# Graph, picks and gathers in a new order: picks one tile ahead, graph heads overlapped, the edge mask added in PSUM

## The edit

The plan of rounds becomes a list of items: `graph` (all four heads of a tile, in four buffers of their own), `step`, `end`, `own`. Only graph tile 0 and four pick-only steps stand ahead of the first gathers. Graph tile 1 is a `graph` item beside tile 0's gathers; the picks run one tile ahead of the gathers (two before). In round n = 1 to 15 the 16 pairs lie two beside `own`, two or three in a step, three in the round's `end`; rounds 1 to 4 hold a fifth graph head. Graph tiles from 2 on are counted by heads. In a head, TensorE now adds the edge mask in PSUM (identity matmul, bf16, then the row of dst), ScalarE makes the leaky part from PSUM, VectorE adds and takes the maximum in one instruction, and the weighted sum multiplies by the head's own 32 columns instead of all 128. In the start, W and the src/dst vectors are multiplied in one pass of 136 columns.

```diff
     return [4] * (blocks // 4) + ([blocks % 4] if blocks % 4 else [])
-def plan_rounds(tiles):
-    def half(first):
-        return [dict(fetch=[first + 2 * s, first + 2 * s + 1, None], turn=[[], [first // 2 + s]]) for s in range(4)]
-    idle = [dict(fetch=[None] * 3, turn=[[], []])] * 4
-    plan = [
-        dict(g=0, k=None, steps=idle, beside=[], q=None, d=None),
-        dict(g=1, k=0, steps=idle, beside=[], q=None, d=None),
-        dict(g=2, k=1, steps=half(0), beside=[], q=None, d=None),
-        dict(g=3, k=2, steps=half(8), beside=[], q=0, d=None),
-    ]
+def plan_steps(tiles):
+    items, pending, count = [], [], dict(pair=0, kept=0, heads=0, met=0)
+    def add(kind, fetch, turn_at, **what):
+        item = dict(kind=kind, fetch=[], turn={}, kept=count["kept"], heads=count["heads"], met=count["met"], **what)
+        for place, wanted in enumerate(fetch):
+            if place in turn_at:
+                item["turn"][place] = list(pending)
+                count["kept"] += len(pending)
+                pending.clear()
+            item["fetch"].append(count["pair"] if wanted else None)
+            if wanted:
+                count["pair"] += 1
+                if count["pair"] % 2 == 0:
+                    pending.append(count["pair"] // 2 - 1)
+        assert len(pending) <= 2
+        items.append(item)
+    def graph(g, fetch):
+        add("graph", fetch, (1, 3), g=g)
+        count["heads"] += 4
+        add("end", [0, 0, 0], (1,), g=g, k=None)
+    def step(fetch, g=None, k=None, q=None, s=0, end=(0, 0, 0)):
+        add("step", fetch, (1, 2), g=g, k=k, q=q, s=s)
+        count["heads"] += g is not None
+        count["met"] += 2 if q else 0
+        g_end = g // 4 if g is not None and g % 4 == 3 else None
+        k_end = k // 4 if k is not None and k % 4 == 3 else None
+        if g_end is not None or k_end is not None or any(end):
+            add("end", end, (1,), g=g_end, k=k_end)
+    def own(d, fetch):
+        add("own", fetch, (0, 1), d=d)
+    graph(0, [0, 0, 0, 0, 0])
+    for s in range(4):
+        step([0, 0, 0], k=s)
+    graph(1, [1, 1, 1, 1, 1])
+    for s in range(4):
+        step([1, 0, 1], g=8 + s, k=4 + s, q=0, s=s, end=[1, 1, 1] if s == 3 else (0, 0, 0))
+    g = 12
     for n in range(1, tiles):
-        first, group = 16 * n, 8 * n
-        turns = [[[group + 1], [group + 2]], [[group + 3], []], [[group + 4], [group + 5]], [[group + 6], []]]
-        plan.append(dict(g=n + 3 if n + 3 < tiles else None, k=n + 2 if n + 2 < tiles else None,
-                         steps=[dict(fetch=[first + 4 + 3 * s + i for i in range(3)], turn=turns[s]) for s in range(4)],
-                         beside=[first + i for i in range(4)], q=n, d=n - 1))
-    plan.append(dict(g=None, k=None, steps=None, beside=[None] * 4, q=None, d=tiles - 1))
-    return plan
+        own(n - 1, [1, 1])
+        extra = 1 <= n <= 4
+        counts = [[1, 0, 1], [1, 1, 0], [1, 1, 0], [1, 1, 1]] if extra else [[1, 0, 1], [1, 1, 1], [1, 1, 1], [1, 1, 1]]
+        if extra:
+            step([1, 0, 1], g=g)
+            g += 1
+        for s in range(4):
+            k = 4 * (n + 1) + s
+            step(counts[s], g=g if g < 4 * tiles else None, k=k if k < 4 * tiles else None, q=n, s=s,
+                 end=[1, 1, 1] if s == 3 else (0, 0, 0))
+            g += 1
+        assert count["pair"] == 16 * (n + 1)
+    own(tiles - 1, [0, 0])
+    return items
...
+            def show_head(m):
+                pe.wait_ge(hide_ready, m // STEPS + 1)
+                for c in range(CH):
+                    cols = slice(c * 512, (c + 1) * 512)
+                    pe.matmul(wide[:, cols], identb[:, :], edge_hide[:, cols], start=True, stop=False)
+                    mm = pe.matmul(wide[:, cols], sel_head[:, m % STEPS, :], dst3[:, cols], start=False, stop=True)
+                mm.then_inc(dst_shown, 1)
+            def sum_head(m, probs):
+                s = m % STEPS
+                pe.wait_ge(gat_exp, m + 1)
+                after(pe, gat_out, m)
+                turn_and_sum(probs, [4] * CH, gat_turned, gat_copied, m * CH,
+                             lambda b: h_all[:, b * P + s * GD:b * P + (s + 1) * GD],
+                             acc[:, 2 * P + s * GD:2 * P + (s + 1) * GD]).then_inc(gat_summed, 1)
+            def graph(it):
+                first = STEPS * it["g"]
+                kept = it["kept"]
+                for s in range(STEPS):
+                    after(pe, dst_used, first + s)
+                    show_head(first + s)
+                    if s == 1:
+                        fetch(it["fetch"][0])
+                for s in range(STEPS):
+                    turn_groups(it["turn"].get(s + 1, []))
+                    kept += len(it["turn"].get(s + 1, []))
+                    fetch(it["fetch"][s + 1])
+                    after(pe, rows_out, kept)
+                    sum_head(first + s, fast_dst[s])
...
+            def end(it):
+                g, k = it["g"], it["k"]
                 if k is not None:
                     pe.wait_ge(codes_ready, k + 1)
-                    after(pe, rows_out, kept_before(st, STEPS))
+                    after(pe, rows_out, it["kept"])
                     pe.transpose(turn[1][:, 0:P], w_tile[:, :], ident[:, :])
                     pe.transpose(turn[1][:, P:2 * P], code_tile[:, :], ident[:, :]).then_inc(codes_turned, 1)
+                fetch(it["fetch"][0])
+                if k is not None:
+                    pe.wait_ge(idx_ready, k + 1)
+                turn_groups(it["turn"][1])
+                fetch(it["fetch"][1])
                 if g is not None:
                     pe.wait_ge(xn1_made, g + 1)
                     pe.transpose(turn[0][:, 0:P], xn_tmp[:, :], ident[:, :]).then_inc(xn1T_made, 1)
-                if k is not None:
-                    pe.wait_ge(idx_ready, k + 1)
+                fetch(it["fetch"][2])
                 if g is not None:
                     pe.wait_ge(xn1T_in, g + 1)
...
+            def bend(m, bent):
+                act.wait_ge(dst_shown, m + 1)
+                act.activation(bent, wide[:, 0:N], ACT.Relu, bias=src4[:, m // STEPS, m % STEPS:m % STEPS + 1],
+                               scale=4.0).then_inc(gat_bent, 1)
+            def exp_head(m, probs):
+                s = m % STEPS
+                act.wait_ge(gat_logit, m + 1)
+                act.activation(probs, probs, ACT.Exp, bias=gs[:, s, 1:2], scale=SLOPE,
+                               accum_out=gs[:, s, 2:3]).then_inc(gat_exp, 1)
+            def graph(it):
+                first = STEPS * it["g"]
+                bend(first, fast_bent[0])
+                bend(first + 1, fast_bent[1])
+                fetch(it["fetch"][0])
+                exp_head(first, fast_dst[0])
+                bend(first + 2, fast_bent[2])
+                exp_head(first + 1, fast_dst[1])
+                bend(first + 3, fast_bent[3])
+                for s in range(STEPS):
+                    keep_groups(it["turn"].get(s + 1, []))
+                    fetch(it["fetch"][s + 1])
+                    if s >= 2:
+                        exp_head(first + s, fast_dst[s])
+                    copy_chunks([4] * CH, gat_turned, gat_copied, (first + s) * CH)
...
-            def graph_logits(g, s):
-                m = STEPS * g + s
-                src = src_dst[:, g, s:s + 1]
-                dve.tensor_scalar(gs[:, 6:7], src, 4.0, None, ALU.mult)
-                dve.tensor_scalar(gs[:, 3:4], src, SLOPE, None, ALU.mult)
-                dve.wait_ge(dst_shown, m + 1)
-                after(dve, gat_summed, m)
-                dve.tensor_tensor_reduce(masked_dst, wide[:, 0:N], edge_hide, 1.0, -3e38, ALU.add, ALU.max,
-                                         gs[:, 0:1]).then_inc(dst_used, 1)
-                dve.drain()
-                dve.tensor_scalar(gs[:, 1:2], gs[:, 0:1], src, None, ALU.add)
-                dve.drain()
-                dve.scalar_tensor_tensor(gs[:, 2:3], gs[:, 1:2], SLOPE, gs[:, 1:2], ALU.mult, ALU.max)
-                dve.drain()
-                dve.tensor_tensor(gs[:, 4:5], gs[:, 3:4], gs[:, 2:3], ALU.subtract)
-            def graph_leaky(g, s):
-                dve.wait_ge(gat_bent, STEPS * g + s + 1)
-                dve.tensor_tensor(masked_dst, masked_dst, att_p[:, 0:N], ALU.add).then_inc(gat_logit, 1)
...
+            def graph_logits(m, probs, bent):
+                s = m % STEPS
+                dve.wait_ge(gat_bent, m + 1)
+                after(dve, gat_summed, m if probs is masked_dst else m - s)
+                dve.tensor_tensor_reduce(probs, wide[:, 0:N], bent, 1.0, -3e38, ALU.add, ALU.max,
+                                         gs[:, s, 0:1]).then_inc(dst_used, 1)
+                dve.drain()
+                dve.tensor_scalar(gs[:, s, 1:2], gs[:, s, 0:1], -SLOPE, None, ALU.mult).then_inc(gat_logit, 1)
...
+            def end(it):
+                g, k = it["g"], it["k"]
                 if k is not None:
                     dve.drain()
```

(144 more changed lines are left out.)

241 lines of the change are left out of this document (115 added, 126 removed).

## The computation

```python
# 1. graph attention over a dense 0/1 adjacency, 4 heads of 32
h = (x @ W).reshape(n, 4, 32)
e = src[:, :, None] + dst.T[None, :, :]      # src, dst: h against the two halves of a
e = where(e > 0, e, 0.2 * e)
e = where(adj[:, None, :] > 0, e, -9e15)
out = einsum('nhm,mhd->nhd', softmax(e), h)  # then layer norm, gamma, beta, residual

# 2. product keys: 8 heads pick 16 of 16384 rows of a key/value table each
sim = einsum(xn @ Wq_pk, pk_keys)            # 2 x 128 similarities a head
top16 of each side, 16 x 16 sums, top16 of these -> scores, indices
k = sum(softmax(scores) * keys_table[indices]);  v = the same of values_table
out = softmax(causal(q @ k.T)) @ v           # 8 heads of 128, then @ Wo, residual

# 3. a sparse mix over adj, and 4. a routed two-layer network (the tail, not touched)
```

## Baseline

| | before |
|---|---|
| median of 3 runs | 3480.16 us |
| the profiled execution's own time | 3477.87 us |
| its span in the trace | 3476.2 us |
| TensorE matmul / weight load busy | 2180.2 / 1526.6 us (63% / 44%) |
| VectorE busy | 1950.8 us (56%) |
| ScalarE busy | 1052.5 us (30%) |
| GpSimd busy | 2078.4 us (60%) |
| mean granted TensorE clock | 0.774 |
| DMA, mean | 100 GB/s |

### Its profile

The page is one execution under the profiler, slowest core; times in us unless marked ns, Lnnn a source line. Parts: engine busy times, 40 slices in busy tenths (PEclk is TensorE's granted clock), DMA queues, the critical chain, the costliest instruction groups (busy, mean ns, idle before and its releaser), DMA issues.

```text
span 3476.2 us, 42178 instructions
## 1 busy us (share of the span) xinstructions
PE 2180.2 (63%) x13842; PEld 1526.6 (44%) x13842; DVE 1950.8 (56%) x6499; ACT 1052.5 (30%) x1958; POOL 2078.4 (60%) x2078
## 2 busy tenths in 40 slices
PE   4425445555656565666666676868685767674776
PEld 4323333334334343444444454645463444454555
DVE  3577756565565656565757574747574521216543
ACT  2222222232222322333333333424242323232332
POOL 0026557777777777767777776767676777750000
PEclk7666666676777777777878787979797879887888
DMA  1013233434343334343434343333333344432110
GB/s 55 14 38 90 85 96 106 125 107 124 109 121 106 122 108 121 108 123 106 128 103 131 99 123 106 112 115 106 107 104 110 112 122 120 119 93 92 67 55 19
DMA packets 164634, 348.20 MB, mean 100 GB/s; under 512 B 38816, under 2 KB 91712, under 8 KB 160192
## 3 DMA queue, kind: packets, MB, share of 16 engines
q0 software_dynamic: 98624, 269.62, 26.4%
q1 hardware_dynamic: 65792, 75.90, 6.7%
HBM read 333.83 MB, written 11.53 MB: 99 GB/s over the span
## 4 chain that ended last, share of the span: by engine, by line
POOL 38%; PE 23%; issue 15%; DVE 14%; ACT 6%; DVEq 2%; DMA 2%; SPq 0%; ACTq 0%; POOLq 0%
POOL ring L571 38%; PE acc L652 9%; PE turn L643 5%; DMA ring<-in_kv_table,idxT 2%; PE wide L662 2%; PE rowsum L624 1%; DVE kv L1035 1%; ACT att_p L875 1%; PE turn L334 1%; PE wide L325 1%; DVE kv L1024 1%; ACT pt_sb L806 1%; DVE pos L1091 1%; DVE sims L1083 1%; ACT att_p L886 1%
## 5 line engine op out<-in xcount | busy, mean ns | idle before, releaser
L571 POOL DMA_INDIRECT ring<-in_kv_table,idxT x2048 | 2067.8, 1010 | 1028.7 <-issue 614.2
L624 PE MATMUL rowsum<-ring,w_block 128*32 128x256 f32 x4096 | 371.4, 464 | 512.7 <-DMA ring<-in_kv_table,idxT 487.7
L652 PE MATMUL acc<-kv,pt_sb 128*128 128x128 f32 x3968 | 623.5, 313 | 84.6 <-ACT pt_sb L806 84.5
L652 PEld LDWEIGHTS acc<-kv,pt_sb 128*128 128x128 f32 x3968 | 566.6, 222 | 130.8 <-ACT pt_sb L806 130.8
L806 ACT ACTIVATE pt_sb<-turn 128x512 f32<-128x512 f32 (+2 forms) x608 | 331.6, 562 | 474.1 <-PE turn L643 472.8
L624 PEld LDWEIGHTS rowsum<-ring,w_block 128*32 128x32 f32 x4096 | 103.6, 121 | 742.3 <-DMA ring<-in_kv_table,idxT 560.6
L643 PE MATMUL turn<-ident,kv 128*128 128x128 f32 x1280 | 253.1, 349 | 183.7 <-ACT kv L877 101.8
L643 PEld LDWEIGHTS turn<-ident,kv 128*128 128x128 f32 x1280 | 203.7, 184 | 233.5 <-issue 179.6
L730 PE MATMUL wide<-kv,qT 128*128 128x512 f32 (+3 forms) x576 | 261.0, 587 | 29.1 <-ACT att_p L886 20.7
L1048 DVE TENSOR_REDUCE att_m<-wide 128x1 f32<-128x128 f32 (+14 forms) x120 | 146.6, 1222 | 145.1 <-PE wide L730 140.4
L290 POOL DMA_DIRECT2D out<-ring x4 | 3.1, 773 | 362.5 <-DVE ring L453 362.5
(11 more groups left out here) (220 smaller groups left out, 3189.9 us busy)
## 6 DMA issues: line engine op xcount, KB each, us to landing
kv<-in_adj SPq DMA_DIRECT2D x32, 1024.0 KB, 5.0
ring<-in_kv_table,idxT POOLq DMA_INDIRECT x2048
wq_pair<-in_Wq SPq DMA_DIRECT2D x64, 128.0 KB
v_dram<-sums_sb SPq DMA_DIRECT2D x128, 64.0 KB
kv<-v_dram SPq DMA_DIRECT2D x16, 512.0 KB
att_p<-in_Wo SPq DMA_DIRECT2D x16, 512.0 KB, 4.7
xt<-in_x SPq DMA_DIRECT2D x16, 64.0 KB, 3.9
x_dram<-x SPq DMA_DIRECT2D x16, 64.0 KB, 2.2
```

What stands on the lines that cost most here:

```text
L571: pool.indirect_dma_start(ring[:, slot, i, :], None, kv_table, bass.IndirectOffsetOnAxis(idxT[:, r % 3, u:u + 1], 0))\
L624: mm = pe.matmul(rowsum[32 * k:32 * k + 32, 0:ROW], w_block[:, at:at + 32], ring[:, slot, k, :], start=(tk == 0), stop=(tk == 3))
L652: mm = pe.matmul(dst, pt_sb[:, q % 2, b * P:(b + 1) * P], rhs(4 * q + b), start=(q + b == 0), stop=(q == len(widths) - 1 and b == widths[q ...
```

## On the chip

The kernel now needs 2.9% less time.

| | before | changed |
|---|---|---|
| median | 3480.2 us | 3377.93 us (3370.47 to 3390.16, 4 runs) |
| ratio | | 0.971, 95% interval 0.9677 to 0.9743 |
| profiled execution / its span | 3477.87 / 3476.2 us | 3383.6 / 3381.9 us |
| lead-in to the first gather | 237.9 us | 188.1 us |
| gather stage (first start to last end) | 2864.9 us | 2830.0 us |

The kernel is 102 us faster, 63 us less than forecast. First the gathers' line, as in the earlier trace rows: durations in ns, first and last start, and what they waited for.

A forecast was written before the change was run, and what follows sets the result against it. The prediction took GpSimd's gathers to set the pace. From 3480 us it took 51 (lead-in), 98 (slot waits) and 15 (behind the last gather) to reach 3316 us; it predicted 3315 us, range 3262 to 3375.

The forecast's parts named there:

- the sum: Whole kernel: 3480 - 51 (lead-in) - 98 (slot waits) - 15 (behind the last gather) = 3316 us.
- Direction and lead-in: Whole kernel faster by over 0.2%: 94%; before the first gather, start near 187 us, -51 us.
- The forecast terms: Before the first gather: graph tile from 80 to about 63 us; pick-only steps 19 us each, where mixed ones took 28.
- Slot waits: Gathers waiting for ring slots not freed by row sums: about 85 of 183 us should stay, -98 us.
- The mask matmuls add TensorE work, but off the path while gathers pace it.: Graph heads on TensorE: added mask work costs no time while GpSimd's gathers set the pace; no term in the total.
- the gathers at 1.31 us each: Gather stage on GpSimd: 2682 us without slot waits, 1.31 us a gather, with no gain forecast from shorter gathers.
- Behind the last gather: Kernel's end: the last attention values no longer follow the gathers, about -15 us.
- The strongest way to the other side: Gathers wait for indices behind longer rounds: 15 us more in 15 rounds, 225 us, about 3540 us; slower: 4%.

## Afterwards

### Why the prediction was wrong in its size

The kernel got faster by a shorter lead-in and shorter gathers, less the longer waits for ring slots: between the two profiled executions -49.8 us ahead of the first gather, -92.5 us of gathers, -12.6 us of issue time, -9.6 us behind the last gather and +70.2 us of slot waits, -94.3 us in all.

The main cause of the missing gain: the four rounds that were given a fifth graph head became longer than their gathers, and the gathers waited 143.5 us for ring slots in them. With the four extra head steps taken away these rounds fell from 194 to 199 us to 163 us each, their waits to 3.1 us, and the kernel from 3377.9 to 3253.7 us. The error of 63 us is smaller than the errors inside the sum, because a gain that was not in it came against them: in the profiled execution 168 us more of slot waits than forecast and 5 us less gained behind the last gather stand against 92.5 us less of gathers and 12.6 us less of issue time. How near the total came is in part luck.

- **Direction and lead-in.** Faster was right, and the first gather started at 188.1 us against 187 forecast. That hit is luck. The graph tile with its heads overlapped took 78 us, not the 63 forecast (81 before), and the picks took 70 us for four steps with the round's end, not 76. The forecast terms (a start at 44.4 us, then 63 and 76) give 183 us and not 187, and the tile began 3.3 us earlier than before, which was in no term.

The chain of waits of the changed kernel, from the start, shows the graph tile (start us, duration us, what). A head's mask and row of dst are written every 8 us (L742), but the sums behind them keep TensorE alone busy, and after the first they run at half speed: the same four transposes (L687) take 0.47 and then 0.91 us.

```profile
48.28 0.61 PE wide L742
...
72.70 0.47 PE turn L687 x4
...
78.60 0.91 PE turn L687 x4
...
117.17 0.49 PE turn L847
```

The last three sums fill the 31 us from 76 to 107 us. At the speed of the first they would take about half of that (31 x 0.47 / 0.91 = 16 us), so by this estimate the slower sums alone account for the 15 us that the graph tile missed. No run tried it.

- **Slot waits: the step that failed.** The prediction let about 85 of the 183 us stay; 253 us did. It named the fifth heads but gave them no time of their own, and it took a step as 22 to 26 us long. In rounds 1 to 4 the extra step took 21 us (31 in round 4, with the norm chain), the full steps (a head with picks and causal attention) 27 to 33 us where no norm chain stood in them, and the gathers that most of the full steps fetch only 20 us. To this comes the norm chain of a finished graph tile (its layer norm up to the transpose on TensorE), which the fifth head pushes away from the round's end: TensorE waited 11 to 13 us for it in rounds 1 to 3, and 7.7 us in round 4, with nothing being fetched. With two pairs moved beside that chain in rounds 1 to 3 the kernel took 3349.0 us, 29 us less. Even with the four head steps taken away 125.1 us of waits stayed, 40 more than forecast: 44.5 us in round 0 (44.6 with them), where the prediction counted on one round in place of two, and 44.4 us in rounds 10 to 12 (43.8 with them), which the prediction did not single out.
- **"The mask matmuls add TensorE work, but off the path while gathers pace it."** The condition was missing in half of the rounds. Left out, the matmuls gave 57 us (3320.8 us): nothing in rounds 5 to 9, which the gathers pace, as do rounds 13 to 15, but 6 to 11 us in each of rounds 0 to 4, 4 to 6 us in each of rounds 10 to 12, and 7 us of lead-in. Nor is there much slack in the rounds that the gathers pace. One more VectorE instruction of 2.3 us in each head cost 2.0 us of time for each, and made rounds 5 to 9 longer by 2 to 11 us too.
- **A gain that was not in the sum.** The prediction kept the gathers at 1.31 us each. Their busy time fell by 92.5 us, because the VectorE addition of two SBUF operands is gone from the head. With such an addition put back into the changed kernel the busy time was 2058.5 us, with the same addition reading PSUM 1975.8 us. Its worth in time depends on where the slack is: those two kernels are 10 us apart (3518.6 and 3508.3 us). In the kernel before, the new head alone gave 43 us, lead-in, slot waits and gathers together; how much of this is the gathers' stretch was not isolated.
- **Behind the last gather** the kernel got 9.6 us shorter, where 15 were forecast. No run shows what became of the rest.
- **The strongest way to the other side**, that with picks only one tile ahead the gathers of every round would wait for their indices, did not come: no gather but the very first waited for its indices (for tile 2 they were there at 573.0 us, its gathers began at 589.7). The rounds 1 to 4 did get longer, by 4 to 22 us each against the kernel before, but through their slot waits.

### What to carry to other kernels

When a producer (here the gathers) and a chain of steps share a round, compare the round's sum of step lengths with the producer's time, round by round. A step that is moved into a round costs its whole length there once the chain is the longer one, and idle producer time in the average says nothing of it. A chain that is cut loose from the place where work covers it must take some of that work along. Adding work to an engine that is 63% busy is not free when its work stands in a chain: 122 us of mask matmuls cost 57 us. And before a total is trusted, compare each term with its measurement: here +168 and -92.5 us hid behind a miss of 63 us.

### What the runs showed of the hardware

- A gather that GpSimd began while VectorE added two 128x2048 f32 operands from SBUF ended 0.81 to 0.82 us after the addition, so that it took up to 3.06 us instead of 0.95 (60 of 62 such gathers). A gather that was already running when the addition began kept its 0.95 us (48 of 48), and with one operand in PSUM and the same 2.29 us there was no stretch at all (113 gathers). The Trainium skill, page "SBUF — State Buffer", section "Who interferes with whom", says that a VectorE instruction with two SBUF inputs contends with a GpSimd instruction that reads SBUF; by that rule a gather, whose indices lie in SBUF, would be held up, and the runs agree.
- TensorE's granted clock fell to its lower level while the engine was almost always busy. The first sum of the graph tile ran at 1.00, the next three, with hardly a pause before them (TensorE was busy 5.22 of the 6 us before), at 0.52 and 0.50, that is 1.2 instead of 2.4 GHz. Columns: from and to, us, then the busy us of TensorE, its weight loads, VectorE, ScalarE and GpSimd (with the number of instructions), the granted clock, DMA share and GB/s.

```profile
70.00:76.00 6.00, 5.22 (x46) 5.14 (x47) 2.68 (x6) 1.97 (x4) 0.00 (x0) 1.00 0.00 0
76.00:90.00 14.00, 13.31 (x64) 12.74 (x63) 0.32 (x2) 5.46 (x8) 0.00 (x0) 0.52 0.00 1
90.00:107.00 17.00, 16.25 (x78) 15.77 (x76) 0.60 (x4) 5.56 (x8) 0.00 (x0) 0.50 0.00 0
```

  The Trainium skill, page "TensorE: Matmul & The Clock Gate", section "Part 1: The HAM clock gate", ties the clock to how busy TensorE has recently been; here 16.25 of 17 us were busy at the lower level, so busy time as the profile counts it does not settle the clock. Why it fell was not tried.
- The narrower sum saved nothing a matmul. The graph heads now multiply by 32 columns and the causal attention by 128; by shapes, the two forms of that line took (busy us, mean ns)

```profile
L696 PE MATMUL acc<-kv,pt_sb 128*128 128x32 f32 x2048 | 329.2, 317 | 10.6 <-ACT pt_sb L892 10.6
L696 PE MATMUL acc<-kv,pt_sb 128*128 128x128 f32 x1920 | 310.7, 318 | 86.5 <-ACT pt_sb L892 86.2
```

  so the measured durations of 32 and 128 columns are the same (317 and 318 ns in the mean, 276 and 275 ns in the median), each with a weight load of its own.
